# Expert rows scattered and fetched over 128 partitions in place of 125

### Which function is being tuned?

```python
def _L0_ffn_ref(x, router_w, w1, b1, w2, b2):      # x: [1, 1250, 768]
    E, C, F, K = (8, 768, 384, 2)
    flat = x.reshape(-1, Cc)
    logits = flat @ router_w.T
    probs = jax.nn.softmax(logits.astype(jnp.float32), axis=-1)
    top_w, top_i = jax.lax.top_k(probs, K)
    top_w = (top_w / top_w.sum(-1, keepdims=True)).astype(x.dtype)
    out = jnp.zeros_like(flat)
    for e in range(E):
        w_e = jnp.sum(top_w * (top_i == e), axis=-1)[:, None]
        h = jax.nn.gelu(flat @ w1[e] + b1[e], approximate=False)
        out = out + w_e * (h @ w2[e] + b2[e])
    return out.reshape(B, T, Cc)
...
x = x + _L0_gnn_ref(_layernorm(x), ...)
x = x + _L0_ffn_ref(_layernorm(x)[None], ...)[0]
x = x + _L1_gnn_ref(_layernorm(x), ...)
x = x + _L1_ffn_ref(_layernorm(x)[None], ...)[0]
```

### Which lines change?

The scatter and the fetch take all 128 partitions of their tiles. The normalized rows get a tile of 128 partitions, of which GpSimd clears partitions 96 to 127 beside the normalization; VectorE waits for that before it writes the rows. The scatter's targets get a tile of their own: an iota gives the three spare partitions 60 different rows directly behind the last slot (the array has two tiles of rows more than there are slots), and VectorE casts the real slots over the first 125 partitions. A second cast fills the slots that the fetch uses; their spare partitions are zero, so that they fetch row 0 of the results, which nobody reads. The six buffers of `combine` get 128 partitions, and VectorE still computes on 125.

```diff
@@ normalize
+            if other:
+                other.wait_cleared(dve)
             if gamma is None:
                 for t in range(NT):
                     dve.tensor_scalar(dst[:, t, :], src[:, t, :], mean_var[:, t, 0:1], std_inv[:, t:t + 1],
...
+        if other:
+            @block.gpsimd
+            def _(pool):
+                other.pool(pool)
@@ class RouterLogits
+    def pool(self, pool):
+        pool.memset(self.h_rows[96:P, :, :], 0.0).then_inc(self.cleared, 1)
+
+    def wait_cleared(self, dve):
+        dve.wait_ge(self.cleared, 1)
@@ assign_slots
+        targets = s.sb("slot_targets", [P, NT, 2], I32)
...
+            pool.iota(targets[:, :, :], [[2, NT], [1, 2]], base=SLOT_TILES * P - 2 * NT * TP,
+                      channel_multiplier=2 * NT).then_inc(spare_set, 1)
+            pool.memset(slots[:, :, :], 0).then_inc(spare_set, 1)
+            pool.wait_ge(spare_set, 2)
             pool.wait_ge(placed, 1)
             for t in range(NT):
                 for c in range(2):
                     pool.indirect_dma_start(out=g.sorted_dram, out_offset=bass.IndirectOffsetOnAxis(
-                        ap=slots[:, t, c:c + 1], axis=0), in_=h[:, t, :], in_offset=None).then_inc(scattered, 16)
+                        ap=targets[:, t, c:c + 1], axis=0), in_=h_rows[:, t, :], in_offset=None).then_inc(scattered, 16)
...
-            dve.tensor_copy(slots[:, :, :], slots_f[:, :, :]).then_inc(placed, 1)
+            dve.wait_ge(spare_set, 2)
+            dve.tensor_copy(targets[0:TP, :, :], slots_f[:, :, :]).then_inc(placed, 1)
+            dve.tensor_copy(slots[0:TP, :, :], slots_f[:, :, :]).then_inc(slots_kept, 1)
...
-            dve.wait_ge(placed, 1)
+            dve.wait_ge(slots_kept, 1)
             dve.wait_ge(tabled, 1)
             dve.wait_ge(added, NT)
@@ combine
-        rows = [s.sb(f"comb_rows{i}", [TP, D]) for i in range(6)]
+        rows = [s.sb(f"comb_rows{i}", [P, D]) for i in range(6)]
...
-                dve.scalar_tensor_tensor(out=g.x[:, t, :], in0=rows[i % 6][:, :], scalar=gates[:, t, c:c + 1],
+                dve.scalar_tensor_tensor(out=g.x[:, t, :], in0=rows[i % 6][0:TP, :], scalar=gates[:, t, c:c + 1],
                                          in1=g.x[:, t, :], op0=ALU.mult, op1=ALU.add).then_inc(added, 1)
@@ moe_layer
-        slots = s.sb("moe_slots", [TP, NT, 2], I32)
+        slots = s.sb("moe_slots", [P, NT, 2], I32)
...
-                h = si.sb("moe_h", [TP, NT, D])
+                h_rows = si.sb("moe_h", [P, NT, D])
```

More of the change, by code:

```diff
@@ L2038, with __init__ @@
 class RouterLogits:
-    def __init__(self, s, g, hT, router_w, logit_ps, expert_weights, first_in):
+    def __init__(self, s, g, h_rows, hT, router_w, logit_ps, expert_weights, first_in):
         X = router_w.shape[0]
+        self.h_rows, self.cleared = h_rows, s.sem("logit_cleared")
         self.g, self.hT, self.router_w, self.logit_ps, self.X = g, hT, router_w, logit_ps, X
@@ L2188, with assign_slots @@
 SLOT_TILES = -(-2 * N // P) + 8
-def assign_slots(g, h, rank, gate, x_experts, slots, gates, b2, gateT, table_i):
+def assign_slots(g, h_rows, rank, gate, x_experts, slots, gates, b2, gateT, table_i):
     X = x_experts
@@ L2223, in assign_slots @@
         biased, added, consts = (s.sem(f"slot_{x}") for x in ("biased", "added", "consts"))
+        spare_set, slots_kept = s.sem("slot_spare_set"), s.sem("slot_slots_kept")
         block = s.block()
@@ L2595, in moe_layer @@
                 hT = si.sb("moe_hT", [128, KC, N])
-                h = si.sb("moe_h", [TP, NT, D])
+                h_rows = si.sb("moe_h", [P, NT, D])
                 logit_ps = si.ps("moe_logits", [128, 512])
                 first_in = si.sem("moe_first_in")
-                normalize(g, "moe_ln", g.x, h, hT, beside=lambda sc: RouterLogits(
-                    sc, g, hT, router_w, logit_ps, expert_weights, first_in))
+                normalize(g, "moe_ln", g.x, h_rows[0:TP, :, :], hT, beside=lambda sc: RouterLogits(
+                    sc, g, h_rows, hT, router_w, logit_ps, expert_weights, first_in))
                 route(g, logit_ps, X, gate, rank, expert_weights)
-                assign_slots(g, h, rank, gate, X, slots, gates, b2, gateT, table)
+                assign_slots(g, h_rows, rank, gate, X, slots, gates, b2, gateT, table)
             experts(g, b1, expert_weights, table[:, :, :].rearrange("p a b -> p (a b)"))
```

### What does the profiler show before the change?

One profiled execution on the slowest core, in us unless ns is written; L12 is line 12 of the kernel. 1 busy time (PEld: TensorE's weight loads), 2 busy tenths in 40 slices (PEclk: granted clock), 3 DMA queues, 4 the chain that ended last, 5 costly groups with the idle time before them and its releaser, 6 DMA issues. The chain is left out here.

```text
span 3011.5 us, 36877 instructions
## 1 busy us (share of the span) xinstructions
PE 2577.1 (86%) x13464; PEld 2053.6 (68%) x13465; DVE 2083.0 (69%) x3004; ACT 1282.9 (43%) x1560; POOL 313.8 (10%) x160
## 2 busy tenths in 40 slices
PE   7887894888854994799999999699999989897989
PEld 3556891323322994455699999599888769896768
DVE  6775899999963554599288889560467688235655
ACT  1573226988920000111477777222565563222511
POOL 0000000000003895000000000251000000000013
PEclk9997556999975997899999999899999999998989
DMA  2467443511005554542555643362534352312003
GB/s 68 135 181 174 149 144 114 194 35 51 17 32 160 199 194 133 211 173 95 162 162 169 179 117 106 111 198 79 179 120 130 99 180 94 84 48 64 1 26 93
DMA packets 165812, 366.01 MB, mean 122 GB/s; under 512 B 29390, under 2 KB 89628, under 8 KB 164769
## 3 DMA queue, kind: packets, MB, share of 16 engines
q1 hardware_dynamic: 120728, 274.54, 30.3%
q10 hardware_dynamic: 35968, 73.97, 6.9%
q0 software_dynamic: 8960, 15.41, 2.0%
HBM read 280.88 MB, written 82.93 MB: 121 GB/s over the span
## 5 line engine op out<-in xcount | busy, mean ns | idle before, releaser
L1593 PE MATMUL gat_acc<-far_u,gat_ft 125*65 125x512 f32 x720 | 286.8, 539 | 57.7 <-DVE far_u L1661 57.3
L1593 PEld LDWEIGHTS gat_acc<-far_u,gat_ft 125*65 125x65 f32 x720 | 93.9, 142 | 246.9 <-issue 154.2
L1053 PE MATMUL rg_out<-rg_w,rg_hT 128*125 128x384 f32 x720 | 234.3, 489 | 0.0
L2183 PE MATMUL rg2a_acc<-rg2a_value_part,rg2a_wts_part 125*125 125x512 f32 x600 | 205.0, 342 | 14.8 <-DVE rg2a_wts_part L1902 11.4
L2184 PE MATMUL rg2a_acc<-rg2a_value_part,rg2a_wts_part 125*125 125x512 f32 x600 | 205.6, 343 | 0.0
L2185 PE MATMUL rg2a_acc<-rg2a_value_part,rg2a_wts_part 125*125 125x512 f32 x600 | 204.1, 340 | 0.0
L1053 PEld LDWEIGHTS rg_out<-rg_w,rg_hT 128*125 128x125 f32 x720 | 135.7, 189 | 97.5 <-issue 1.8
L1628 ACT ACTIVATE far_u<-gat_rows,gat_ks 125x1250 f32<-125x1250 f32 x118 | 156.8, 1329 | 43.1 <-PE gat_acc L1593 34.1
L1641 DVE TENSOR_TENSOR far_u<-far_u,gat_lowb 125x1250 f32<-125x1250 f32 x120 | 174.4, 1454 | 0.4 <-PEq L701 0.4
L1661 DVE SCALAR_TENSOR_TENSOR far_u<-far_u,counts_u 125x1250 f32<-125x1250 f32 x120 | 174.4, 1454 | 0.0
L370 PE MATMUL sums<-src_hot,key_hot 125*125 125x512 bf16 (+1 forms) x618 | 139.4, 355 | 27.0 <-DVE key_hot L305 25.5
(11 more groups left out here) (530 smaller groups left out, 6434.1 us busy)
## 6 DMA issues: line engine op xcount, KB each, us to landing
rg2a_values<-values_dram SPq DMA_DIRECT2D x89, 384.0 KB, 3.3
rg1a_counts<-counts_dram SPq DMA_DIRECT2D x26, 820.3 KB
rg_mask<-far_dram SPq DMA_DIRECT2D x60, 312.5 KB, 3.6
moe_raw<-in_L_ffn_w SPq DMA_DIRECT2D x16, 1152.0 KB, 5.7
relw_chunk<-in_L_gnn_W ACTq DMA_DIRECT2D x36, 384.0 KB, 3.1
gat_rows<-rows_dram SPq DMA_DIRECT2D x10, 1250.0 KB, 5.7
sorted_dram<-gat_zeros SPq DMA_DIRECT2D x30, 384.0 KB, 9.0
values_dram<-rg_stage ACTq DMA_DIRECT2D x30, 384.0 KB, 2.3
```

The costliest lines, as they stand in the source:

```text
L1053: last = pe.matmul(self.out_ps[n % 2][:, a, 0:384], self.hT[:, c, t * TP:(t + 1) * TP], self.w_sb[r % 2][:, c, a * 384:(a + 1) * 384], sta ...
L1593: last = pe.matmul(acc[h % 2][0:WIDTH, b, 0:c1 - c0], ft[:, t, h, :], wts[i % HB][:, c0:c1], start=(t == 0), stop=(t == NT - 1))
L2183: pe.matmul(out, still[0], moving[0], start=first, stop=False)
```

### How long did it take before?

| | us or share |
|---|---|
| Median of 3 runs (lowest, highest) | 3018.88 (3018.45, 3022.26) |
| Profiled execution: its own time | 3013.21 |
| Profiled execution: span | 3011.5 |
| PE, DVE, ACT, POOL busy | 86%, 69%, 43%, 10% |
| DMA queue q0 (software_dynamic, GpSimd's indirect DMAs) | 8960 packets, 15.41 MB |
| First and last start of the scatter's DMAs | 918.8 and 947.4 |
| Start of the first loads of sorted rows by `experts` | 966.2 |
| First and last start of the fetching DMAs in `combine` | 1172.2 and 1204.9 |
| Time from issue to landing, lowest/median/highest: scatter | 2.8/8.5/16.6 |
| The same for the fetches | 6.9/8.0/9.8 |

### Did it help?

Run time went down by 0.75%.

| | before | after |
|---|---|---|
| Median of 6 runs, us | 3020.88 | 2999.02 |
| Lowest and highest, us | 3018.45, 3022.74 | 2982.73, 3002.78 |
| Ratio, 95% interval | | 0.9925 [0.9911, 0.9939] |
| Profiled execution, us | 3013.21 | 2996.08 |
| First scatter issue to the experts' first load | 47.4 | 29.5 |

The change makes the kernel 0.75% faster, about 22 us of 3021; forecast were 3006 us and a gain of 13. The two stages of the change gave 17.9 and 7.9 us in the profiles. The median before is now one of six runs; the 3018.88 ahead of the prediction was that of the first three.

The account below looks back on a forecast made before the run. Indirect DMAs, slow singly and unevenly spread over the engines, were taken to set the end of both stages. 3018.9 - 8.5 (scatter) - 4.5 (fetch) gave about 3006 us, range 3000 to 3013.

Parts of the forecast that it names:

- both terms of the sum: Scatter's barrier at 956 to 958 instead of 966.2, minus 8 to 9 us; fetch stage, minus 4 to 5 us.
- 5 engines of 16 before, and an uneven end: First scatter alone: share 0.30, 125 rows as 5 times 25; at the end few engines work, again 0.30 from 957 to 960.
- the engine time was carried over: Scatter: 31.5 us of each engine times 128/125 is 32.3, ending at 952.6 from the first packet at 920.3.
- ten tiles arrive at 1.6 us each: Fetch: VectorE starts at about 1177 instead of 1179.2; ten tiles at 1.6 us of DMA each reach 1193.
- The floor that was named for the second half: Fetch after 1193: VectorE bounds at about 1.9 us a step; last statistics end near 1213 instead of 1217.5.
- the way to the other side: Both stages: issues at 2.2 us instead of 1.5 would bound, about 3 us later each, 3025 us; slower 0.02.
- what was added: Clearing of 32 partitions on idle GpSimd, done before rows are written; iota, small memset and 0.2 us cast, beside the path.

### Why was the prediction too small?

The prediction was 3006 us with a range of 3000 to 3013, and 13 us of gain summed from two stages. The kernel took 2999.02 us, 0.75% less than before [0.61%, 0.89%]: the direction was right, the time just outside the range, and both terms of the sum too small. The scatter was put at 8.5 us and gave 17.9 in its stage, the fetch at 4.5 and gave 7.9; between medians of whole kernels with one of them alone it was 15.4 and 6.5.

**The main cause of the gain.** An indirect DMA over 125 partitions runs on 5 of the 16 DMA engines; over 128 it runs on all 16, and each packet is faster too. With one DMA in flight, 5 packets of data ran at once with 125 partitions and 16 with 128, and from its first packet on it moved 82 and 401 GB/s. The scatter's 20 DMAs need 19.7 us of each engine in place of 31.5, mostly because a packet of 6,144 bytes takes 244 ns in place of 384. The scatter's stretch, in which everything waits for the last landing, fell from 47.4 to 29.5 us and the fetch's from 45.8 to 37.9. With the scatter alone on 128 partitions the kernel took 3005.66 us against 3021.05, with the fetch alone 3014.53. The number of engines is the largest divisor up to 16 of the number of partitions in every count tried: 5, 14, 1, 15, 16 and 16 packets at once with 125, 126, 127, 120, 112 and 128. The sharpest is 127, which is prime: one packet at a time, and 3154.12 us. The Trainium skill (DMA: Bandwidth & Descriptors, section "Why a DMA increments its semaphore by 16 and not by 1") states that rule, with 1 for 127, and the traces agree; the exception it names, by which some direct copies get all 16 engines whatever the count, is not what these indirect ones do.

**Right, in part by luck: 5 engines of 16 before, and an uneven end.** The prediction read a share of 0.30 with one DMA in flight as 125 rows split as 5 times 25. The packets at once show 5 engines. But that share was measured from 0.47 us before the first packet; from the first packet on it is 0.35, so its closeness to 5/16 is in part an accident. The same 0.30 near the scatter's end is another thing: there 7 packets at once fell to 4. That few engines work at the end held. From the last issue's end to the experts' first load it was 17.6 us before and is 4.2 us now.

**Wrong: the engine time was carried over.** The prediction scaled the 31.5 us that the queue's packets took before by 128/125 to 32.3 us, and so let the scatter end near 954.6, a stretch of about 38 us and a gain of 8.5 (its own end, 956 to 958 for 966.2, gives 8 to 10). It measured 19.7 us, a stretch of 29.5 and a gain of 17.9. A packet's duration was taken for a property of its bytes. It also depends on the split: the fastest packets of this size take 233 ns with 125 partitions and 235 with 128, but with 125 a quarter of them take over 440 ns, and with 128 none over 253. That more engines alone do not give the gain, the run with 126 partitions shows. It works with 14 engines and its issues cost 0.99 us, nearly as with 128, but its packets take 335 ns, the queue needs 26.5 us of each engine, the scatter takes 37.1 us, which is close to what was predicted for 128, and the kernel takes 3006.88 us. With 120 and 112 partitions, on 15 and 16 engines, packets took 315 and 321 ns. What holds the packets up with these counts stays open.

**Wrong in the same way: the fetch.** The prediction let ten tiles arrive at 1.6 us each, by the old engine time, and VectorE bound from then on, with 4 to 5 us gained. VectorE's first sum came 3.9 us after the first issue in place of 7.0 (the prediction had about 5), and its tenth ended 17.3 us after it in place of 24.0 (the prediction had 20.8): the sums came 1.38 us apart and the first ten issues 1.31 us apart, not 1.6. The engine time of a fetch is 1.24 us (24.8 for 20). From there to the end of the last statistics it took 20.0 us, as was predicted. Told by the first statistics (kernel before, then after), they came 26.7 and 20.6 us after the first issue, and the rest of the stage took 19.1 and 17.3; that is 6.1 and 1.8, together the 7.9:

```profile
1198.90 1.01 DVE L557 BATCH_NORM_STATS2 row_stats<-x_all 125x6 f32<-125x384 f32 x2
```

```profile
1171.02 1.01 DVE L564 BATCH_NORM_STATS2 row_stats<-x_all 125x6 f32<-125x384 f32 x2
```

The floor that was named for the second half, 1.9 us of VectorE a step, holds now at 1.85 (start to start of its sums).

**Not seen: issues became cheaper.** They were taken as constant at 1.5 us, and the way to the other side was that they could become dearer with 16 engines. GpSimd needs 0.97 us in place of 1.19 for one. In the kernel with the scatter alone on 128 partitions it needed 0.97 for a scatter and 1.20 for a fetch, in that with the fetch alone 1.19 and 0.96. That goes with the packets of 8 bytes that the records show beside the data, on the engines that take no part as their number suggests: 2640 of those for 20 DMAs over 125 partitions, 18,900 for 127 (where an issue takes 2.55 us), none for 128. No run changes them alone, so that they are the reason is argued and not shown. With 1.28 us from start to start the scatter is now bound by GpSimd's issuing: 24.4 us for 19 steps, then 1.0 and 4.2. The share of the engines is only 0.76 in full flow (930 to 940), where it was 0.88 before:

```profile
930.00:940.00 10.00, 10.00 (x16) 4.96 (x16) 3.82 (x4) 0.00 (x0) 7.87 (x8) 0.50 0.88 223
```

So the miss of the scatter has two parts. With the new engine time and the old issues the stretch would have been about 34 us, by my estimate (28.6 for 19 steps at 1.51, 1.2 for the last issue and 4.2 behind it); of the 9.4 us that it was better than predicted, about 5 are the engine time and 4.5 the cheaper issues.

**Right: what was added is free.** The clearing of 32 partitions took 6.5 us on GpSimd and ended 5.4 us before VectorE came to the rows, and the scatter's first DMA starts at 915.1, not later than the 918.8 before.

**A trap in the comparison.** The spans of the two profiled executions differ by 17.2 us although the two stages gained 25.8: the one before had a short stretch of half the TensorE clock in the last layer (20.5 us; 47.8 in the kernel after and in five of the six with other numbers of partitions) and was 7.7 us under its own median. The medians, with 21.9 us between them, are the fair measure, and the stages say where it comes from.

### What carries over to other kernels?

Look at the DMA share while one indirect DMA is alone in flight, and begin the stretch at its first packet: it was 0.35 here with 5 engines of 16 and 0.99 with all, and with a share so low the partition count is worth changing even at the price of spare rows and a memset. Go to 128 itself; 126 kept half of the gain in the two stages (two thirds between the medians), 127 lost 133 us against 125, and 112, although a multiple of 16, still had packets of 321 ns. When engine time is carried from one layout of a transfer to another, give it a lower bound from the fastest packets in the records (here 233 ns, where the mean was 384) beside the value by the mean, and ask the same of the price of an issue.

### What did the runs show that was not expected?

- Engines that take no part in an indirect DMA seem to get packets of 8 bytes, nearly as many each as a working engine has packets of data, if their number is read so: 11 idle engines times 12 are the 132 for each DMA over 125 partitions (13 packets of data on a working engine), 15 times 63 the 945 for each over 127 (64 of data).
- GpSimd stands still for 25 to 26 us after each 7 issues of the scatter over 127 partitions, as if room for packets had run out; what it waits for no run shows. In the scatter over 125 it never did.
- In the kernel before, the packets of one scatter alone in flight (12 of 6,144 bytes from 920.8 to 921.5) already took 420 ns on average, with 5 at once. So they are not slow only because several DMAs or many engines run at once.
- In the fetch too 128 partitions have the faster packets, but with a smaller gap: 308 ns against 355 for 6,144 bytes, and 22% of them took over 253 ns. Over 126 partitions they took 419, and that fetch gained only 2.7 us on the one over 125.
- The scatter's time per issue hardly depends on the rows and grows with the packets of 8 bytes: 0.94 us for 112 and 0.97 for 128 partitions with none of them, 1.00 for 120 with 4, 0.99 for 126 with 8, 1.19 for 125 with 132 and 2.55 for 127 with 945. From 128 that is 1.7 ns for each such packet, with 125 and with 127 alike.
